# A batched adapter product with a gated residual: half-size staging pieces, a two-queue head, another order on VectorE, and GpSimd instructions of 512 columns

**Trace summary.** The page is one execution under the profiler, slowest core; times in us unless marked ns, Lnnn a source line. Parts: engine busy times, 40 slices in busy tenths (PEclk is TensorE's granted clock), DMA queues, the critical chain, the costliest instruction groups (busy, mean ns, idle before and its releaser), DMA issues.

```text
span 1518.3 us, 16297 instructions
## 1 busy us (share of the span) xinstructions
PE 1356.5 (89%) x5808; PEld 1106.4 (73%) x5808; DVE 1117.4 (74%) x859; ACT 590.1 (39%) x714; POOL 833.0 (55%) x320
## 2 busy tenths in 40 slices
PE   0779998899989998899997999889988999989995
PEld 0658876788777887678876888668876788767884
DVE  5984877858887598866888578884877858887552
ACT  0433325433344343433344333443334533354333
POOL 0746456564647456563764647646456554647461
PEclk9989999899999999999999999999999999999998
DMA  9575576756855866848569566685586666865602
GB/s 203 118 205 111 111 168 179 208 126 131 176 178 166 181 131 133 238 126 189 112 139 249 138 140 138 169 240 119 122 176 179 189 138 131 175 183 151 139 1 111
DMA packets 109939, 235.97 MB, mean 155 GB/s; under 512 B 11554, under 2 KB 11554, under 8 KB 109858
## 3 DMA queue, kind: packets, MB, share of 16 engines
q1 hardware_dynamic: 100866, 201.37, 58.4%
q10 hardware_dynamic: 8992, 33.56, 5.9%
HBM read 201.33 MB, written 33.55 MB: 155 GB/s over the span
## 4 chain that ended last, share of the span: by engine, by line
PE 45%; DVE 23%; DMA 12%; issue 9%; POOL 6%; SPq 2%; ACT 1%; DVEq 1%; ACTq 0%
PE psum L814 8%; PE psum L823 8%; PE psum L816 8%; PE psum L858 7%; PE psum L852 7%; PE psum L850 7%; DMA raw<-weight 7%; POOL ring_lo L760 6%; DVE wblk L400 4%; DVE x L428 3%; DMA raw<-x 3%; DVE ring_lo L395 3%; DVE xs L374 2%; DVE wcl L328 2%; SPq L234 2%
## 5 line engine op out<-in xcount | busy, mean ns | idle before, releaser
L760 POOL TENSOR_TENSOR ring_lo<-wcl,ring_hi 128x1024 fp32r<-128x1024 f32 x128 | 334.0, 2622 | 493.8 <-ACT ring_hi L583 493.8
L760 POOL TENSOR_TENSOR ring_lo<-wblk,ring_hi 128x1024 fp32r<-128x1024 f32 x160 | 433.5, 2719 | 163.9 <-ACT ring_hi L583 163.9
L814 PE MATMUL psum<-ring_hi,xc_hi 128*128 128x512 f32 x1024 | 409.7, 400 | 81.8 <-DVE xc_lo L362 46.2
L583 ACT CAST ring_hi<-wblk 128x1024 fp32r<-128x1024 f32 x224 | 235.5, 1054 | 521.3 <-PE psum L823 239.4
L816 PE MATMUL psum<-ring_hi,xc_lo 128*128 128x512 f32 x1024 | 407.1, 398 | 0.0
L850 PE MATMUL psum<-ring_hi,xs 128*128 128x512 f32 x896 | 355.4, 397 | 0.0
L852 PE MATMUL psum<-ring_hi,xs 128*128 128x512 f32 x896 | 354.6, 396 | 0.0
L328 DVE STREAM_TRANSPOSE wblk<-raw 128x1024 f32<-128x1024 f32 x128 | 156.4, 1222 | 211.1 <-DMA raw<-weight 125.8
L858 PE MATMUL psum<-ring_lo,xs 128*128 128x512 f32 x896 | 248.3, 400 | 49.9 <-DVE ring_lo L395 47.2
L814 PEld LDWEIGHTS psum<-ring_hi,xc_hi 128*128 128x128 f32 x1024 | 197.2, 193 | 130.2 <-ACT ring_hi L583 46.9
L428 DVE TENSOR_TENSOR x<-psum,x 128x1024 f32<-128x1024 f32 x144 | 173.6, 1214 | 134.3 <-PE psum L858 117.6
(11 more groups left out here) (44 smaller groups left out, 625.0 us busy)
## 6 DMA issues: line engine op xcount, KB each, us to landing
raw<-weight SPq DMA_DIRECT2D x512, 256.0 KB, 8.3
raw<-x SPq DMA_DIRECT2D x128, 256.0 KB, 8.3
x<-x SPq DMA_DIRECT2D x32, 1024.0 KB, 6.5
out<-x ACTq DMA_DIRECT2D x32, 1024.0 KB, 4.3
ids<-adapter_ids SPq DMA_DIRECT2D x1, 0.0 KB
len_i<-lengths ACTq DMA_DIRECT2D x1, 4.0 KB, 2.6
taps<-conv_w ACTq DMA_DIRECT2D x1, 2.5 KB, 4.4
```

Source lines behind the costliest of these rows:

```text
L583: nc.scalar.copy(ring_hi[:, g % RING, :], unit_source(u)).then_inc(hi_ready, 1)
L760: nc.gpsimd.tensor_tensor(ring_lo[:, g % RING, :], unit_source(u), ring_hi[:, g % RING, :].bitcast(F32), ALU.subtract).then_inc(lo_pool, 1)
L814: nc.tensor.matmul(acc, xc_hi[:, 2 * w + k, rows], hi, start=first(t) and k == 0, stop=False, skip_group_check=True)
```

**Starting point.**

| what | value |
|---|---|
| time, median of 3 runs | 1523.31 us (1520.42 to 1524.78) |
| the profiled execution's own time | 1520.14 us |
| its span | 1518.3 us |
| granted clock of TensorE, mean | 0.968 |
| busy: PE, PEld | 1356.5 us (89%), 1106.4 us (73%) |
| busy: DVE, ACT, POOL | 1117.4 us (74%), 590.1 us (39%), 833.0 us (55%) |
| DMA | 235.97 MB in 109939 packets, mean 155 GB/s |

**Computes.**

```python
# x (8, 512, 2048), weight (16, 2048, 2048), conv_w (1, 1, 5), all float32
w = weight[adapter_ids]
x = x + einsum('bsi,boi->bso', x, w)
# lengths per batch, 9 to 1986 of T = 2048 columns
mask = (arange(T)[None, :] < length[:, None])
y = einsum('bet,bt->be', x, mask) / length[:, None]
yc = conv1d(y over the 512 rows, conv_w, padding 2)
out = x + x * sigmoid(yc)[:, :, None]
```

**Change tried.**

- A raw piece holds one half of the contraction of x or of a chunk (index `g`: 0 for blocks, 1 for plain): six buffers of 512 KB in place of three of 1 MB, one transpose for each. The runs that a piece reads in memory are 256 elements long in place of 512. The pieces of a chunk come blocks first; of x, plain first; at the head the plain halves of x and of the first chunk come first.
- The first 14 pieces are loaded half by SyncE's queue and half by ScalarE's. The loads of lengths and taps stand behind them.
- VectorE prepares lengths and band during the first pair, no longer before the first transpose; the second residual of the first batch waits for that, since the band's scratch lies in `x1`. VectorE's order changes in every pair (below); `add_g11` moves behind `add_e1`, and the row sum after it.
- `turn_blocks` no longer waits until the plain part of the chunk before is used up; the rounding waits name the half that they need.
- GpSimd forms the low part of a weight unit in two instructions of 512 columns; one semaphore increment follows the second.
- The convolution of the previous batch runs after the whole second plain unit, no longer in the middle of it.

The renamed helpers (`turn_plain`, `turn_plain_x`, `turn_block_x`, `make_s32`, `make_s4`, `lo_x5`) hold the operations of the old ones, split; the calls of SyncE follow the order of `pieces`.

```diff
-READS = ["cl21", "g11", "s1", "e1", "s2", "s3", "e12", "cl22", "b21"]
+READS = ["cl21", "s1", "e1", "g11", "s2", "s3", "e12", "cl22", "b21"]
...
     for z in range(ZS):
-        pieces += [("x", 0, z), ("w", 0, 0, z)]
+        pieces += [("x", 0, 1, z), ("w", 0, 0, 1, z)]
+    pieces += [("x", 0, 0, z) for z in range(ZS)] + [("w", 0, 0, 0, z) for z in range(ZS)]
     for n in range(N):
-        pieces += [("w", n, 1, z) for z in range(ZS)]
-        if n % PAIRS == PAIRS - 1 and n + 1 < N:
-            pieces += [("x", n // PAIRS + 1, z) for z in range(ZS)]
+        pieces += [("w", n, 1, 0, z) for z in range(ZS)]
+        pieces += [("w", n, 1, 1, z) for z in range(ZS)]
         if n + 1 < N:
-            pieces += [("w", n + 1, 0, z) for z in range(ZS)]
+            if n % PAIRS == PAIRS - 1:
+                pieces += [("x", n // PAIRS + 1, 1, z) for z in range(ZS)]
+                pieces += [("x", n // PAIRS + 1, 0, z) for z in range(ZS)]
+            pieces += [("w", n + 1, 0, 0, z) for z in range(ZS)]
+            pieces += [("w", n + 1, 0, 1, z) for z in range(ZS)]
+    HEAD = 14
...
-        raw = [sb(f"raw{i}", [P, ZS, ROWS]) for i in range(RAWS)]
+        raw = [sb(f"raw{i}", [P, ZS, HALF]) for i in range(RAWS)]
...
-                    sp.wait_ge(turned, 2 * (s - RAWS + 1))
-                for q in range(QUADS):
+                    sp.wait_ge(turned, s - RAWS + 1)
+                for q in range(QUADS // 2 if s < HEAD else QUADS):
                     sp.dma_start(raw[s % RAWS][BLK * q:BLK * (q + 1)],
                                  source[:, q].rearrange("n b c i -> (n b) c i")).then_inc(raw_loaded[s % RAWS], 16)
...
+            def turn_blocks(n, c):
+                if n > 0 or c == 1:
+                    if c == 0:
+                        dve.wait_ge(lo_pool, pool_los(n - 1, ("P", 6, 1)))
+                    elif n > 0:
+                        dve.wait_ge(lo_pool, pool_los(n - 1, ("P", 4, 1)))
+                    if n > 0:
+                        dve.wait_ge(t_made, ts_made(n - 1, 4, 1))
+                for z in range(ZS):
+                    turn(("w", n, c, 0, z),
+                         wblk[:, 2 * c:2 * c + 2].rearrange("p s j o -> p (s j) o")[:, :, z * P:(z + 1) * P])
...
-            prepare_lengths()
-            prepare_band()
             for z in range(ZS):
-                turn_x(0, z)
-                turn_w(0, 0, z)
-            for u in range(4):
-                lo_plain_x(0, u)
+                turn_plain_x(0, z)
+                turn(("w", 0, 0, 1, z), wcl[:, :, z * P:(z + 1) * P])
+            turn_block_x(0, 0)
+            turn_block_x(0, 1)
+            lo_plain_x(0, 0)
+            turn_block_x(0, 2)
+            turn_block_x(0, 3)
+            lo_plain_x(0, 1)
+            turn_blocks(0, 0)
+            lo_plain_x(0, 2)
+            lo_plain_x(0, 3)
             make_s1(0)
...
+                turn_blocks(n, 1)
                 if p == 0:
                     if b > 0:
                         lo_plain_x(b, 3)
-                    make_s234(b)
-                turn_chunk(n, 1)
-                if p == 0:
-                    dve.wait_ge(x_lo_pool, x_los_pool(b, ("P", 2)))
-                    dve.wait_ge(s_made, sums_made(b, "S4"))
-                    lo_x(b, 5, S1)
-                add_cl21(n)
+                    make_s32(b)
+                if n > 0:
+                    if p == 0:
+                        make_s4(b)
+                    turn_plain(n, 1)
+                    if p == 0:
+                        lo_x5(b)
                 lo_w(n, ("P", 1, 0))
                 make_t1(n, 0)
                 lo_w(n, ("P", 1, 1))
                 make_t1(n, 1)
-                add_g11(n)
+                if n == 0:
+                    make_s4(b)
                 lo_w(n, ("P", 5, 0))
                 make_t2(n, 0)
                 lo_w(n, ("P", 5, 1))
+                if n == 0:
+                    lo_x5(b)
+                    turn_plain(n, 1)
+                add_cl21(n)
                 add_s1(n)
                 make_t2(n, 1)
+                add_e1(n)
                 if p == 0:
                     lo_x(b, 6, S2)
-                add_e1(n)
                 make_t3(n, 0)
                 make_t3(n, 1)
+                add_g11(n)
                 if p == 0:
                     lo_x(b, 3, S4)
                     lo_x(b, 7, S3)
                 if ahead:
+                    for z in range(ZS):
+                        turn_plain_x(b + 1, z)
                     for z in range(ZS // 2):
-                        turn_x(b + 1, z)
+                        turn_block_x(b + 1, z)
                 add_s2(n)
+                if n == 0:
+                    prepare_lengths()
                 if ahead:
                     for z in range(ZS // 2, ZS):
-                        turn_x(b + 1, z)
+                        turn_block_x(b + 1, z)
                 make_t4(n, 0)
                 make_t4(n, 1)
                 if ahead:
                     lo_plain_x(b + 1, 0)
                     lo_plain_x(b + 1, 1)
                     make_s1(b + 1)
+                if n + 1 < N:
+                    turn_blocks(n + 1, 0)
                 add_s3(n)
                 if n + 1 < N:
-                    turn_chunk(n + 1, 0)
+                    turn_plain(n + 1, 0)
                 add_e12(n)
                 add_cl22(n)
+                if n == 0:
+                    prepare_band()
                 if p == PAIRS - 1:
                     masked_sums(b, range(2), "e12")
                 if ahead:
                     lo_plain_x(b + 1, 2)
...
+            load_head(("x", 0, 1, 0), x_v[bass.ds(0, 1), 0, 1])
+            act.wait_ge(ids_loaded, 16)
+            adapter = act.value_load(ids[0:1, 0:1], min_val=0, max_val=ADAPTERS - 1)
+            load_head(("w", 0, 0, 1, 0), w_v[bass.ds(adapter, 1), 0, 0, 1])
+            for z in range(1, ZS):
+                load_head(("x", 0, 1, z), x_v[bass.ds(0, 1), z, 1])
+                load_head(("w", 0, 0, 1, z), w_v[bass.ds(adapter, 1), 0, z, 1])
+            for z in range(ZS):
+                load_head(("x", 0, 0, z), x_v[bass.ds(0, 1), z, 0])
+            for z in range(HEAD - 3 * ZS):
+                load_head(("w", 0, 0, 0, z), w_v[bass.ds(adapter, 1), 0, z, 0])
...
                 round_w(n, ("P", 6, 1))
-                row_sum(n, 0, 0, "s1")
+                round_w(n, ("C", 1, 1))
+                row_sum(n, 0, 0, "g11")
                 if p == 0:
                     round_x3(b)
                     round_x7(b)
-                round_w(n, ("C", 1, 1))
...
                 g = unit(n, u)
                 pool.wait_ge(hi_ready, g + 1)
-                nc.gpsimd.tensor_tensor(ring_lo[:, g % RING, :], unit_source(u),
-                                        ring_hi[:, g % RING, :].bitcast(F32), ALU.subtract).then_inc(lo_pool, 1)
+                for k in range(2):
+                    half = slice(k * ROWS, (k + 1) * ROWS)
+                    last = nc.gpsimd.tensor_tensor(ring_lo[:, g % RING, half], unit_source(u)[:, half],
+                                                   ring_hi[:, g % RING, half].bitcast(F32), ALU.subtract)
+                last.then_inc(lo_pool, 1)
...
+                    plain(n, u, range(ST), lambda t: w == 0, w == 3).then_inc(unit_used, 1)
                     if w == 1 and p == 0 and b > 0:
-                        plain(n, u, (0, 1), lambda t: False, False)
                         convolve(b - 1)
-                        mm = plain(n, u, (2, 3), lambda t: False, False)
-                    else:
-                        mm = plain(n, u, range(ST), lambda t: w == 0, w == 3)
-                    mm.then_inc(unit_used, 1)
```

More of the change, by code:

```diff
@@ L74, in lora_gate_program @@
     ZS = 4
-    RAWS = 3
+    RAWS = 6
     LOAD_INC = 16 * QUADS
-    x_v = x.rearrange("n (z c b) (q i) -> n z q b c i", z=ZS, b=BLK, q=QUADS)
-    w_v = weight.rearrange("a (m z c b) (q i) -> a m z q b c i", m=CHUNKS, z=ZS, b=BLK, q=QUADS)
+    SETUP_STEPS = 12 + 2 * (CHUNKS - 1) + 1 + 2 * (TAPS - 1)
+    x_v = x.rearrange("n (z c b) (q g i) -> n z g q b c i", z=ZS, b=BLK, q=QUADS, g=2)
+    w_v = weight.rearrange("a (m z c b) (q g i) -> a m z g q b c i", m=CHUNKS, z=ZS, b=BLK, q=QUADS, g=2)
     res_v = x.rearrange("n (h t p) (r j) -> n r h p t j", h=2, p=P, r=PAIRS)
@@ L231, in load, with load_x, load_w @@
                 if s >= RAWS:
-                    sp.wait_ge(turned, 2 * (s - RAWS + 1))
-                for q in range(QUADS):
+                    sp.wait_ge(turned, s - RAWS + 1)
+                for q in range(QUADS // 2 if s < HEAD else QUADS):
                     sp.dma_start(raw[s % RAWS][BLK * q:BLK * (q + 1)],
                                  source[:, q].rearrange("n b c i -> (n b) c i")).then_inc(raw_loaded[s % RAWS], 16)
[L237 to L241, removed]
+            def load_x(b, g, z):
+                load(("x", b, g, z), x_v[bass.ds(b, 1), z, g])
+            def load_w(n, c, g, z, adapter):
```

(90 more changed lines are left out.)

41 lines of the change are left out of this document (18 added, 23 removed).

**Effect.** New time over old: 0.9193, so faster.

The new kernel takes 1401.17 us, median of 4 runs (1397.45 to 1402.2), against 1524.05 us before: ratio 0.9193, 95% interval 0.9169 to 0.9217. The profiled execution has a span of 1395.6 us against 1518.3 us, with the granted clock of TensorE at 0.99 against 0.968.

What follows compares the result with a forecast made beforehand. The prediction took TensorE to bound the kernel, with only its idle time to be won: 1523 − 19 (head) − 21 (seven hand-overs) = 1483 us, range 1460 to 1506 us.

Steps and rivals of the forecast that it cites:

- the forecast's term for these hand-overs: At the seven hand-overs between batches: 3 of 13.4 us idle won in each, −21 us in all.
- a wait that goes would partly return behind the next: At the hand-overs: VectorE and transfers stay nearly full, so only 3 of 13.4 us were taken as won each time.
- The head, −19 us forecast: Before and after the first matmul: it comes 14 us earlier, and 5 us less is lost to late weights until 110 us.
- TensorE's idle 13.4 us: At the hand-over shown: TensorE idle for 90 − 76.6 = 13.4 us, taken as what could be won there.
- the new order: At the hand-overs: a weight unit's low parts before the sums into x act on 47.2 us of waits for ring_lo.
- the mechanism: At the hand-overs: GpSimd's shorter instructions should shorten VectorE's 2883 ns sums, seemingly held up by 2719 ns instructions; no separate size.
- the load queue's share: In the loads: runs of 1 KB double the packets, raising the share from 58.4% to perhaps 70%, within the terms' allowance.
- the way to a slower kernel: At every hand-over: costly 1 KB packets, queue nearly 90%, weights some 8 us later, about 1560 us; slower had chance 0.09.

**Why the prediction was right in direction and far off in size.**

Forecast were 1483 us, in a range of 1460 to 1506; measured were 1401 us. The main cause of the outcome is the hand-over between batches, where two parts of the change work together: GpSimd's instructions of half the length, and the weight blocks turned early out of half pieces. With both undone the kernel took 1457.3 us, 56 us more, of 123 us won in all. The step that failed is the forecast's term for these hand-overs: 3 of 13.4 idle us won in each, seven times, −21 us, because VectorE and the transfers would stay nearly full and a wait that goes would partly return behind the next. The seven gave 122.7 − 14.2 = 108.5 us of the span, 15.5 us each (the 14.2 are the head's, below).

**The head, −19 us forecast.** The forecast took the first matmul to come 14 us earlier, at 200 GB/s, and TensorE to lose 5 us less behind it, since the block halves are loaded first and VectorE prepares lengths and band (the matrices of the convolution) later. The first matmul came after 25.3 us, not 46.2: 20.9 us earlier, with loads at 271 GB/s in the first 20 us (185 before). The 5 us did not come. In the first batch's second pair of chunks stand a new wait of TensorE, 9.3 us, and a granted clock of 0.94 over 90 us. Ahead of them SyncE's queue stood 16.7 us for VectorE's band, which is now made from 116.6 to 126.1 us; it holds back the second residual and with it the weight pieces behind it, and VectorE then waited 9.55 us for one of these. No run moved the band back, so this is read from the trace alone. In its first 200 us the new kernel did 677 matmuls against 614; 63 x 90/399 = 14.2 us is the head's net.

```profile
SPq L261 <- DVE band L345: 16.7, 1, 16.7
```

**What a hand-over costs.** The forecast counted TensorE's idle 13.4 us. It cost 18.9 us, since the matmuls around the gap ran at a lower granted clock: 315 in 90 us in place of 399. Of the 122.7 us of the span, 29.8 are shorter matmuls. "TensorE: Matmul & The Clock Gate" of the Trainium skill (section "Part 1: The HAM clock gate") likewise has the clock throttled when idle, at 1.2 in place of 2.4 GHz, and released by activity; the rows here agree (0.92 in the hand-over before, 1.00 after).

**A wait that the forecast left out.** It set the new order, low parts of the weight ahead of the sums into x, against the waits for VectorE's low parts. TensorE also waited 35.5 us for the sums themselves, 15 times, and the forecast put that at nothing; 1.1 us of it is left. Between 110 and 1450 us the waits before were 39.0 us for VectorE's low parts, 33.8 for the sums, 11.2 for the row means and 2.7 for GpSimd's low parts.

**What came back.** "A wait that goes will partly return behind the next" was wrong. Nothing of size stood behind: 391 and 395 of 399 matmuls are done in the two hand-overs shown. VectorE was not full either, with 75.0 of 90 us busy in the first hand-over before and 73.2 after; it was held up and waited, one behind the other. From the row means to the first low part of the weight it took 27.4 us, of which 7.0 were a wait for the last weight piece and some 4.2 the hold-up of two sums by GpSimd. That took 18.0 us after the change. Over all seven hand-overs it took 25.0 to 27.6 us before and 18.0 us after.

**GpSimd's halves.** The forecast named the mechanism and gave it no term. It is the largest single part: with whole instructions again the new kernel takes 1455.9 us, 55 us more, and VectorE is busy for 1172.4 us in place of 1058.0. In the kernel before, halves alone gave 23 us (1521.3 to 1498.2). "SBUF — State Buffer" of the Trainium skill (section "SBUF: two separate sides") says that VectorE and GpSimd share a pair of ports as "an exclusive lock, not a bandwidth split", held for a whole instruction. The traces agree: a two-input operation of VectorE that starts while GpSimd works ends 1.1 us, about its own length, after GpSimd's instruction. Its hold-up is 2.1 us with GpSimd instructions of 1024 columns (2.4 us long when not held up themselves) and 1.1 us with 512 (1.3 us long). In the new kernel VectorE's busy time goes down with their length: 1172.4, 1058.0 and 1021.7 us for 1024, 512 and 256 columns. At 256 the time is hardly better (1393.7 us): behind the head TensorE waits for GpSimd's low parts alone, 9.9 us with 512 and 10.5 us with 256, and GpSimd grows to 1037.4 us.

**The blocks' early turning.** Turned late, behind the waits of before, the new kernel takes 1440.7 us, 40 us more. With both this and GpSimd's halves undone it takes 1457.3 us, as much as with GpSimd's halves alone undone (1455.9). So neither part has a price of its own. Early turning is worth 40 us with halves and nothing with whole instructions; halves are worth 55 us with early turning, 17 us with late turning (1457.3 to 1440.7) and 23 us in the kernel before. The forecast added up terms that only work together. The stretch from the row means to the first low part shows one reason. With early turning and whole instructions VectorE no longer waits in it (0.1 us), but in six of the seven hand-overs all three sums of x are held up, 3.3 to 3.4 us each, and it lasts 22.8 us. With both parts undone it lasts 21.6 to 23.0 us, of which 2.3 to 3.6 are waits, and two of the three sums are held up. What early turning takes off the waits, the hold-ups take back. In the new kernel none of the three is held up (1.2 us each). How the rest of a hand-over shares out between the two was not tried further.

**The rest.** The sums into x behind the low parts are worth 6.5 us (1407.7 us with them first). The convolution's place is worth nothing in the new kernel (1397.8 us with the old one, interval overlapping). Its wait was 14.8 us in total before, but 3.6 of these belong to the last batch's close and stayed; the 11.2 us of the hand-overs went because the row means now come early enough. With GpSimd, blocks, sums and convolution all undone 1472.2 us remain, 49 us under the kernel before. In its first 200 us that kernel did 660 matmuls, 46 more than the kernel before, so by the same count 10 us are the head's. The other 39, between 5 and 6 for each hand-over, fall to the smaller pieces in six buffers, with their order and waits; these were not taken apart. VectorE's wait for the last weight piece in the first hand-over is 3.9 us there and was 7.0.

**The packets.** The forecast took the load queue's share of the 16 engines' time to rise from 58.4% to 70%, and named as the way to a slower kernel that a packet of 1 KB costs three quarters of one of 2 KB. The share is 60.0% for 188994 packets, on average 0.0709 us each (0.600 x 16 x 1395.6 us over the packets); it was 58.4% for 100866, 0.1406 us each. "DMA: Bandwidth & Descriptors" of the Trainium skill (section "Specifications") sets the least size for full rate at 512 bytes; the run here, at 1 KB, agrees.

**What to carry to other kernels.**

Where two engines' instruction durations come in two or three clusters (1.2, 2.3, 3.3 us for one shape), look at what the other engine runs at that moment, and try shorter instructions there: here halves gave 55 of 123 us, though only 17 to 23 us while the order behind them was the old one. Price a stall of TensorE by the matmuls missing from the stretch, not by its idle time. Do not assume that a wait that goes comes back: look in the trace whether another one stands behind it. Undo changes one by one and in pairs; parts that share a wait do not add up.

**What the runs showed of the hardware that was not expected.**

- Halving the run in memory from 2 KB to 1 KB halved the mean time of a packet (0.1406 to 0.0709 us): no fixed part shows. A 128 KB load of a weight piece by SyncE landed in a median of 3.9 us, one of 256 KB in 8.3 us.
- With the head's loads on two queues the transfers reached 271 GB/s in the first 20 us, against 185 with one. Whether the two queues alone did this is not shown: before, SyncE's queue also stood 8.8 us in this stretch for transposes, which VectorE began only after lengths and band.
- Splitting a GpSimd operation of 1024 columns in two costs 3148 against 2719 ns, in four 3632 (4 x 908), by the mean of its spans in the trace, which hold its own waits for VectorE. By the shortest spans it is 2 x 1273 = 2546 and 4 x 715 = 2860 against 2377 ns.
